# Two attention layers on eight cores: x and the q, k, v weights laid out by pairs of row tiles, and the opening loads merged two by two

**Profiler page.** How to read it: one execution, slowest core, us unless ns; L and a number is a source line. 1 busy time by engine, 2 the same in 40 slices (tenths; PEclk the granted TensorE clock), 3 DMA queues, 4 the chain that set the end, 5 groups by cost and what they waited for, 6 DMA issues and landing times.

```text
span 506.4 us, 14386 instructions; the slowest of 8 cores (503.0 to 506.4 us)
## 1 busy us (share of the span) xinstructions
PE 460.5 (91%) x5272; PEld 276.2 (55%) x5272; DVE 329.2 (65%) x593; ACT 385.8 (76%) x721; POOL 303.4 (60%) x170
## 2 busy tenths in 40 slices
PE   3989998999999999899819999999989999999997
PEld 1354575557655566456404435765657556665563
DVE  2787694787678857736476677866764678473043
ACT  3957788888888897995628487887898889979730
POOL 7535577567765787774013565686567666878820
PEclk9999999999999999999957999999999999999999
DMA  7910140010000400200000100200000012000004
GB/s 180 296 25 1 30 140 3 9 35 3 2 1 22 128 2 1 66 2 3 1 0 1 42 1 23 65 2 1 23 23 1 3 23 64 1 4 1 3 22 145
DMA packets 10691, 17.74 MB, mean 35 GB/s; under 512 B 1408, under 2 KB 5504, under 8 KB 10624
## 3 DMA queue, kind: packets, MB, share of 16 engines
q1 hardware_dynamic: 10624, 16.83, 11.5%
HBM read 10.50 MB, written 2.10 MB: 25 GB/s over the span
## 4 chain that ended last, share of the span: by engine, by line
PE 70%; ACT 12%; issue 8%; DVE 5%; DMA 2%; POOL 2%; POOLq 0%; ACTq 0%; SPq 0%; DVEq 0%
PE g_bank L628 17%; PE s_bank L698 9%; PE s_bank L699 8%; PE m_bank L646 6%; PE o_bank L717 5%; PE o_bank L718 5%; PE o_bank L719 5%; ACT p_f L971 4%; ACT p_hi L972 4%; PE g_bank L653 3%; PE o_bank L646 2%; PE s_bank L653 2%; DVE maxes L1108 2%; PE g_bank L752 2%; POOL p_lo L538 2%
## 5 line engine op out<-in xcount | busy, mean ns | idle before, releaser
L538 POOL TENSOR_TENSOR p_lo<-p_f,p_hi 128x1024 f16<-128x1024 f32 x126 | 269.7, 2144 | 129.3 <-ACT p_hi L972 129.0
L971 ACT ACTIVATE p_f<-s_bank 128x512 f32<-128x512 f32 x256 | 154.5, 604 | 52.8 <-PE s_bank L699 49.4
L972 ACT ACTIVATE p_hi<-s_bank 128x512 f16<-128x512 f32 x256 | 154.5, 604 | 0.0
L1108 DVE TENSOR_REDUCE maxes<-m_bank 128x1 f32<-128x512 f32 x182 | 122.5, 686 | 35.9 <-PE m_bank L646 34.4
L698 PE MATMUL s_bank<-q_a,k_a 128*128 128x512 f16 x256 | 97.1, 379 | 12.4 <-ACT p_hi L972 7.9
L717 PE MATMUL o_bank<-v,p_hi 128*128 128x65 f16 x960 | 99.2, 194 | 1.9 <-DVE o_pair L1129 0.8
L718 PE MATMUL o_bank<-v,p_hi 128*128 128x64 f16 x960 | 99.4, 193 | 0.0
L719 PE MATMUL o_bank<-v,p_lo 128*128 128x65 f16 x960 | 99.0, 193 | 0.0
L699 PE MATMUL s_bank<-q_b,k_b 128*128 128x512 f16 x256 | 96.8, 378 | 0.0
L717 PEld LDWEIGHTS o_bank<-v,p_hi 128*128 128x128 f16 x960 | 88.5, 97 | 11.9 <-issue 4.5
L718 PEld LDWEIGHTS o_bank<-v,p_hi 128*128 128x128 f16 x960 | 88.0, 99 | 7.2
(11 more groups left out here) (216 smaller groups left out, 734.5 us busy)
## 6 DMA issues: line engine op xcount, KB each, us to landing
w_in<-w_qkv SPq DMA_DIRECT2D x5, 768.0 KB, 6.1
x_f<-x SPq DMA_DIRECT2D x8, 256.0 KB, 8.3
proj_in<-w_proj SPq DMA_DIRECT2D x4, 512.0 KB, 5.9
k_b<-k_a SPq DMA_DIRECT2D x16, 128.0 KB, 2.3
q_a<-q_a SPq DMA_DIRECT2D x16, 128.0 KB, 2.3
out<-y SPq DMA_DIRECT2D x8, 256.0 KB, 2.5
y<-w_qkv SPq DMA_DIRECT2D x2, 768.0 KB, 12.1
w_in<-w_qkv SPq DMA_DIRECT2D x4, 192.0 KB, 6.1
```

Source lines behind the costliest of these rows:

```text
L538: pool.tensor_tensor(p_lo[:, u % 2, mt:mt + 2, :], p_f32[:, j % RING, :].rearrange("p (t n) -> p t n", t=2), p_hi[:, u % 2, mt:mt + 2, :], ...
L971: act.activation(p_f32[:, j % RING, half_cols(T % 2)], s[:, :], ACT.Exp, scale=EXP_SCALE)
L972: act.activation(p_hi[:, u % 2, T % MT, :], s[:, :], ACT.Exp, scale=EXP_SCALE).then_inc(p_made, 1)
L1108: dve.tensor_reduce(maxes[:, h, mh, nt:nt + 1], m[:, :], AX.X, ALU.max).then_inc(max_read, 1)
```

**Timings so far.**

| what | value |
|---|---|
| median of 3 executions | 507.44 us |
| lowest, highest | 506.79, 526.51 us |
| profiled execution, its own time | 507.96 us |
| profiled execution, span of the slowest core | 506.4 us |
| spans of the eight cores | 503.0 to 506.4 us |
| PE, ACT, DVE, POOL busy | 91%, 76%, 65%, 60% of the span |
| chain that ended last | PE 70%, ACT 12%, issue 8%, DVE 5%, DMA 2% |
| DMA over the whole span | mean 35 GB/s |
| DMA, by 40 slices of 12.7 us, the first three | 180, 296, 25 GB/s |

**Task.**

```python
# layer 0, x: (8, 512, 1024)
qkv = einsum('oc,bcn->bon', w_qkv, x)               # (8, 3*512, 1024)
q, k, v = split by 3, then by 8 heads of 64
attn = softmax(einsum('bhdn,bhdm->bhnm', q, k) * 64 ** -0.5)
out = einsum('bhnm,bhdm->bhdn', attn, v)
out = einsum('oc,bcn->bon', w_proj, out)
x = group_norm(out, 8 groups) * gamma + beta + x
# layer 1
h = group_norm(x, 8 groups) * norm_w + norm_b
q, k, v = split(einsum(qkv_w, h) + qkv_b)
h = attention(q, k, v)                              # as above
x = x + einsum(proj_w, h) + proj_b
```

**Patch.** The host stores x as (half, pair of row tiles, partition, 2 tiles, 512 columns) and the weights of q, k and v as (head pair, pair of row tiles, partition, 2 tiles, 384 columns), so what one partition receives from a load of two row tiles is contiguous in memory: 4,096 bytes of x, or 3,072 bytes of weights, where rows of 2,048 and 1,536 bytes were read before. The first twelve loads become six: by turns two of weights (384 KB each) and two of x in half 0 (512 KB each), then two of x in half 1. A semaphore now stands for two row tiles. The loads of the weights of the other pairs keep their number and size and read the new layout. The compute instructions and their order are the same.

```diff
-    x = nc.dram_tensor("x", (C, N), F32, kind="ExternalInput").ap()
-    w_qkv = [nc.dram_tensor(f"w_qkv{n}", (C, 3 * C), F32, kind="ExternalInput").ap() for n in range(LAYERS)]
+    x = nc.dram_tensor("x", (NH, CT // 2, P, 2, COLS), F32, kind="ExternalInput").ap()
+    w_qkv = [nc.dram_tensor(f"w_qkv{n}", (PAIRS, CT // 2, P, 2, PW), F32, kind="ExternalInput").ap() for n in range(LAYERS)]
...
-            def load_x(k, nh):
-                sp.dma_start(x_f32[:, k, half_cols(nh)], x[k * P:(k + 1) * P, half_cols(nh)]).then_inc(x_loaded[nh][k], 16)
+            def load_x(part, nh):
+
+                ks = slice(2 * part, 2 * part + 2)
+                sp.dma_start(x_f32[:, ks, half_cols(nh)], x[nh, part]).then_inc(x_loaded[nh][part], 16)
...
-            for k in range(CT):
-                sp.dma_start(stage(0, 0)[:, k, :], w_qkv[0][k * P:(k + 1) * P, pair_cols(0)]).then_inc(w_loaded[k], 16)
-                load_x(k, 0)
-            for k in range(CT):
-                load_x(k, 1)
+            for part in range(CT // 2):
+                ks = slice(2 * part, 2 * part + 2)
+                sp.dma_start(stage(0, 0)[:, ks, :], w_qkv[0][0, part]).then_inc(w_loaded[part], 16)
+                load_x(part, 0)
+            for part in range(CT // 2):
+                load_x(part, 1)
             sp.dma_start(params[:, :], params_dram).then_inc(params_loaded, 16)
             for p in range(1, PAIRS):
-                sp.dma_start(stage(0, p), w_qkv[0][:, pair_cols(p)].rearrange("(k p) n -> p k n", p=P))\
+                sp.dma_start(stage(0, p).rearrange("p (a k) n -> p a k n", k=2), w_qkv[0][p].rearrange("a p k n -> p a k n"))\
                     .then_inc(pair_loaded[p - 1], 16)
...
             def split_x(k, nh):
-                act.wait_ge(x_loaded[nh][k], 16)
+                act.wait_ge(x_loaded[nh][k // 2], 16)
...
             for k in range(CT):
-                act.wait_ge(w_loaded[k], 16)
+                act.wait_ge(w_loaded[k // 2], 16)
                 weights_high((QKV, 0, 0), k)
                 split_x(k, 0)
```

More of the change, by code:

```diff
@@ L310, in build_program @@
                      {Q0: o_bank[0], Q1: s_bank[1], K0: g_bank[0], K1: g_bank[1], "v": o_bank[1]}]
-        x_loaded = [[sem(f"x_loaded{nh}_{k}") for k in range(CT)] for nh in range(NH)]
-        w_loaded = [sem(f"w_loaded{k}") for k in range(CT)]
+        x_loaded = [[sem(f"x_loaded{nh}_{part}") for part in range(CT // 2)] for nh in range(NH)]
+        w_loaded = [sem(f"w_loaded{part}") for part in range(CT // 2)]
         pair_loaded = [sem(f"pair_loaded{p}") for p in range(1, PAIRS)]
@@ L457, in load_next @@
                 sp.wait_ge(w_low, W_DONE[before, CT - 1])
-                sp.dma_start(stage(1, p), w_qkv[1][:, pair_cols(p)].rearrange("(k p) n -> p k n", p=P))\
+                sp.dma_start(stage(1, p).rearrange("p (a k) n -> p a k n", k=2), w_qkv[1][p].rearrange("a p k n -> p a k n"))\
                     .then_inc(next_loaded[p % 2], 16)
@@ L1429, in by_pair, with by_half @@
     def by_pair(w):
-        w = np.asarray(w).reshape(3, tiles, P, c)
-        return np.ascontiguousarray(w.transpose(3, 1, 0, 2).reshape(c, 3 * c))
+        w = np.asarray(w).reshape(3, tiles, P, tiles // 2, 2, P)
+        return np.ascontiguousarray(w.transpose(1, 3, 5, 4, 0, 2).reshape(tiles, tiles // 2, P, 2, 3 * P))
+    def by_half(image):
+        return np.ascontiguousarray(np.asarray(image).reshape(tiles // 2, 2, P, -1, COLS).transpose(3, 0, 2, 1, 4))
     def tiled(a):
@@ L1444 @@
     cores = list(range(CORES))
-    in_maps = [{"x": np.ascontiguousarray(x[b].reshape(c, height * width)), **shared} for b in cores]
+    in_maps = [{"x": by_half(x[b]), **shared} for b in cores]
     res = run_bass_kernel_spmd(build_program(), in_maps, core_ids=cores)
```

**Forecast.** Behind the first 17 us TensorE, ScalarE and VectorE were taken to set the pace; in the opening, earlier landing and six later products (2.56 us) cancel within a microsecond, giving 507.2 us, 8 times in 10 between 505.2 and 508.8.

**After the run.** New time over old: 1.0403, so slower.

The changed kernel took 527.56 us (median of 4 executions, 527.49 to 544.47), and its ratio to the kernel before was 1.0403, 95% interval [1.0358, 1.0448]: slower, where no change was forecast. The profiled execution took 527.61 us, with a span of 526.1 us.

What follows compares the result with a forecast made beforehand.

Steps and rivals of the forecast that it cites:

- Only the opening can pay: First 17 us of a 506.4 us span: only there can time change; behind it TensorE, ScalarE and VectorE set the pace.
- a result slower by over 2%: Whole kernel: a time more than 2% above the kernel before, given a chance of 0.02.
- The price: Opening, TensorE: six products of row tile 0, 2.56 us at 0.43 us each, come behind the load, no longer during it.
- The gain: Opening loads: the first 896 KB move a quarter faster and land near 7.5 us, where the fourth load landed at 9.11.
- The core that was read: Opening before the change: fourth load landed at 9.11 us, queues moved only 174 GB/s between 5 and 10 us.
- The run without a gap: Opening, TensorE: 24 unbroken products, about eleven at 0.43 us and 13 at 0.22 us, take about 7.6 us.
- From the landing to the first product: Opening: x lands near 7.5 us, products start near 8.9 us, after rounding (0.64 us) and remainder (0.70 us).
- ScalarE's last rounding: Opening, ScalarE: five roundings, 3.29 us together, end at a time similar to before.
- The sum: Opening: faster landing and later products cancel within a microsecond, products ending near 16.5 us; later slack may swallow either.
- the slower alternative: Opening: rate does not rise, pair lands at 9.1 us, products end near 18.1, 1.2 us carried through: 508.6 us.

**Why the prediction was wrong.**

The main cause of the measured 527.56 us is a lowered TensorE clock in pairs of cores, not the loads. In the profiled execution cores 2 and 3 were granted 0.81 of full clock from 274 to 434 us and cores 4 and 5 from 18 to 178 us; they spanned 522.9 to 526.1 us, while the four other cores ran the same program, with the same merged loads, in 503.9 to 505.5 us. In two later measurements the unaltered changed kernel took 508.19 us against 507.18, ratio 1.0024 [1.0013, 1.0036], and 507.56 against 507.01, ratio 1.0020 [1.0006, 1.0034]; in all 119 executions there that stayed under 512 us, of either kernel and its variants, no core was below 0.983, and in each of the 8 above at least two cores were at 0.93 or less.

Point by point:

- "Only the opening can pay": behind the first 17 us the prediction let nothing differ between the two kernels. This step failed. It is true of what the change moves, but the measured time holds a term that the prediction put at nothing, a lowered clock of TensorE behind the opening: from 274 to 434 us core 2 finished 1458 products where core 6 finished 1715, and its span came out 20.6 us longer (526.1 against 505.5). The table of before had shown such a time, an execution of 526.51 us among three, 4% over the others, and the prediction gave only 0.02 to a result slower by over 2%. A 4% mode in the kernel before belongs into the range, or at least into the chance of a slower result, since a few executions can all fall into it: 4 of 4 did, against 2 of 4 of the kernel before.
- The price: six products, 2.56 us at the slow spacing, move from the shadow of the load to behind it. Right that they move: with the loads merged the first product started at 8.44 to 10.16 us on the eight cores, before at 6.71 to 7.47 us; with the new layout and twelve single loads it stayed at 6.74 to 7.52 us.
- The gain: the first 896 KB were to land a quarter faster, near 7.5 us instead of 9.11. This term was mis-sized. On the slowest core they landed at 8.21 us (8.77 us in a repeated run): from the first issue at 1.06 us 7.15 us instead of 8.05, an eighth faster. The rate did rise, by a quarter: between 2 us and that landing core 2 moved 234 GB/s, and core 5 of before 187 GB/s between 2 us and its landing. But core 2 had then moved 1.45 MB, core 5 1.33 MB, of which the 896 KB are 0.92 MB in both; the loads queued behind took more of the faster rate.
- The core that was read. The prediction took 9.11 us and 174 GB/s from the slowest core, whose opening was the longest of the eight. Over the eight cores of before the rate from 5 to 10 us was 171 to 298 GB/s (median 200), after 226 to 286 (median 260). The rounding that follows the landing started at 7.59 to 9.41 us before (median 8.47) and at 6.87 to 8.59 us after (median 7.81): by the median the landing gained 0.7 us, where the prediction had 1.6.
- The run without a gap: 24 products in 7.6 us. Right. On the slowest core they took 7.63 us, from 9.87 us to 17.50 us, where the 25th began, and 6.82 to 7.90 us over the eight cores. But the gap that this was to save stood on four cores only (0.96 to 1.37 us on three, 0.17 us on one); the other four ran the 24 products without a stop before the change, in 7.31 to 8.20 us.
- From the landing to the first product the prediction allowed 1.4 us (7.5 to 8.9), the rounding and the remainder alone; it took 1.65 us before (9.11 to 10.76) and 1.66 us after (8.21 to 9.87). ScalarE's last rounding ended as forecast, at 16.51 us on core 2 against 16.52 before.
- The sum, gain and price cancelling within a microsecond, with 0.2 us to the good: nearly. Without lowered cores the change costs 0.5 to 1.0 us by the medians, 1.0 to 1.2 us by the ratios. By the median of the eight cores the first product came 2.3 us later and the 25th 1.3 us later, and 1.0 and 1.2 us later in two further executions. That cost is inside the range of 505.2 to 508.8 and has the size of the slower alternative that the prediction named, 508.6 us; but that alternative had the rate not rising and the pair landing at 9.1 us, and neither is so. The agreement in size is luck.
- Layout and merge apart: the new layout with twelve single loads gave a ratio of 1.0010 [0.9999, 1.0021], the six merged loads from the old layout 1.0005 [0.9992, 1.0018]; neither alone is told from before. The 25th product started at 16.29 and 16.00 us by the median of the cores, between the 15.44 of before and the 16.47 to 16.76 of the changed kernel. The small cost is shown for the two together only, and its place, the opening, rests on one to three traced executions of each kernel.

What a lowered stretch costs can be read in one execution. At 0.81 for 160 us, work bound by TensorE alone would lose, by an estimate, 160 x 0.19 = 30 us; the cores lost about 20 (526.1 against 505.5). Part of the difference is that TensorE's idle time in the stretch shrank from 8.0 us on core 6 to 4.3 us on core 2 (before one group of score products, between 290 and 430 us, from 4.6 to 1.7 us); the rest was not traced. Cores with a lower mean clock lose more: 542.9 us on a core at 0.876 in the changed kernel, 564.1 to 565.2 us on four cores at 0.809 in the kernel before.

What stays open: what starts a lowered stretch, and whether the later, closer start of the products makes one likelier. In all, 7 of 29 executions of the changed kernel and 4 of 62 of the kernel before took over 512 us; pooled, that would be a chance of about 2 in 100 at equal odds, but 6 of these 11 come from one measurement of eight executions, the one that raised the question. That measurement's chip may lower its clock more readily than the two others; this rival is untested.

**What to carry to other kernels.**

Before believing a change of a few per cent in a program on all cores, put the span and the granted clock of every core side by side: cores that run the same program in the same execution are a control without further runs, and here they separate 0.2% of change from 4% of clock. An outlier in the few times of before is a mode that the next measurement can consist of; give it a chance in the forecast. And merging two loads of which the first alone lets work begin trades that early work for bandwidth: price the work that leaves the shadow against the landing of the pair, which came later here than the mean rate suggests, since later loads had moved 0.5 of the first 1.45 MB. Read such an opening on all cores: the slowest one had the longest opening of the eight, and a gap that four others did not have.

**What the runs showed of the hardware.**

The granted clock has a level between its two usual ones: 0.81 of 2.4 GHz. It came to two neighbouring cores at a time (2 and 3, 4 and 5), about 9 us after the first product in the opening of cores 4 and 5 and about 10 us after the restart at the layer boundary in cores 2 and 3, lasted about 160 us in both cases, and ended while TensorE went on working: core 2 was busy 63.41 of the next 66 us at 1.00. The product of 512 columns took 433 ns in the record instead of 379. The pairs of the profiled execution are not the whole of it: in six of the eight lowered executions of the two later measurements all four cores of one die were lowered and none of the other, in one of them, of the kernel before, to a mean of 0.809.

In the Trainium skill, the page "TensorE: Matmul & The Clock Gate", section "Seeing it yourself", describes a peak-current limiter that takes a whole die to 13/16 of the clock (81.2%) when a third core of it computes densely, holds it while the load lasts, and is not tripped by all-zero operands. The trace agrees on the level, and the six executions agree on the die. The rest differs: in the profiled execution cores 0 and 1 stayed at 0.986 while 2 and 3 of the same die were lowered, 119 of 127 executions with all eight cores at work had no core below 0.983, and both traced stretches ended under load. Zero weights are in accord, none lowered in 21 executions, but only the weights of the projections are zero there, not every operand, and no run here makes more of it.

In the opening the granted clock reads 1.00 while products of 512 columns follow each other every 0.43 us, as they would at 1.2 GHz, which gives 512 columns 0.427 us (on core 5 of before, six products from 6.71 to 9.2 us); there, from about 15 us on, they follow every 0.22 us. In the opening the spacing of the products, not the column of the clock, tells the level.
